# One 1,024-column score tile and one exponential per pair of blocks, in place of two alternating 512-column tiles

## What was changed

The two 512-column buffers `pb[2]` and `pb[3]` become the halves of one buffer `pb23` of 1,024 columns; `pb[3]` is now a view shifted by 512 columns. In the loop over key blocks, two neighbouring segments form a pair: both score matmuls go into the halves of `pb23`, one exponential reads all columns of the pair, and both O matmuls of a pair come one pair later. A head has 24 pairs: 16 of two segments and 8 of one. The S matmuls of every pair write the same `pb23`.

```diff
-    pb = [P.psum(f"pb{i}", 128, 512) for i in range(8)]
+    pb = [P.psum(f"pb{i}", 128, 512) for i in range(2)]
+    pb23 = P.psum("pb23", 128, 1024)
+    pb.append(pb23)
+    pb.append(ColShift(pb23, 512))
+    pb += [P.psum(f"pb{i}", 128, 512) for i in range(4, 8)]
...
+class ColShift:
+    def __init__(self, buf, off):
+        self.buf = buf
+        self.off = off
+    def __getitem__(self, idx):
+        rs, cs = idx
...
+            cs = slice((cs.start or 0) + self.off, (cs.stop or 0) + self.off)
...
+        return self.buf[rs, cs]
...
     def stage_jloop(bloc, n):
         qt, kt, vt = qtd[n % 2], ktd[n % 2], vtd[n % 2]
-        segs = []
+        pb23 = ctx["pb23"]
+        prs = []
         for jb in range(NT_B):
             i0 = 128 * jb
...
+            for base in (0, 1024):
+                if i0 < base + 1024:
+                    prs.append((jb, base, max(i0, base)))
...
-        LAGS = 2
-        for idx in range(nseg + LAGS):
-            if LAGS <= idx < nseg + LAGS:
-                jb, q4, ci, nw = segs[idx - LAGS]
-                PT = PTd[(idx - LAGS) % 2]
-                opv = pb[4 + q4][0:65, (ci % 512):(ci % 512) + nw]
-                mm(P, opv, ..., PT.sub(0, 128, ci, ci + nw), ...)
+        npr = len(prs)
+        for idx in range(npr + 1):
+            if 1 <= idx:
+                jb, base, c0 = prs[idx - 1]
+                PT = PTd[(idx - 1) % 2]
+                for q4 in (2 * (base // 1024), 2 * (base // 1024) + 1):
...
+                    opv = pb[4 + q4][0:65, (ci % 512):(ci % 512) + (ce - ci)]
+                    mm(P, opv, ..., PT.sub(0, 128, ci, ce), ...)
-            if idx < nseg:
-                jb, q4, ci, nw = segs[idx]
+            if idx < npr:
+                jb, base, c0 = prs[idx]
                 i0 = 128 * jb
                 PT = PTd[idx % 2]
-                spv = pb[2 + idx % 2][0:128, 0:nw]
-                mm(P, spv, ...)
-                act(P, PT.sub(0, 128, ci, ci + nw), spv, AF.Exp, ...)
-                if ci == i0:
+                for q4 in (2 * (base // 1024), 2 * (base // 1024) + 1):
...
+                    spv = pb23[0:128, (ci - base):(ce - base)]
+                    mm(P, spv, ...)
+                act(P, PT.sub(0, 128, c0, base + 1024),
+                    pb23[0:128, (c0 - base):1024], AF.Exp, ...)
+                if c0 == i0 and i0 >= base:
                     tt(P, PT.sub(0, 128, i0, i0 + 128),
                        PT.sub(0, 128, i0, i0 + 128), sb["tri01"].full, ...)
```

More of the change, by code:

```diff
@@ L505, in build_prog @@
     sb["bpool"] = P.sbuf("bpool", 128, 14336, BF16)
-    pb = [P.psum(f"pb{i}", 128, 512) for i in range(8)]
+    pb = [P.psum(f"pb{i}", 128, 512) for i in range(2)]
[3 more added lines that the diff above has]
+    pb += [P.psum(f"pb{i}", 128, 512) for i in range(4, 8)]
+    ctx_pb23 = pb23
     dma(P, "sync", sb["consts_sb"].full, io["consts"].full, tag="pre.c")
@@ L512, in build_prog @@
     P.n_preload = 3
-    return dict(P=P, io=io, sc=sc, sb=sb, pb=pb, side=[])
+    return dict(P=P, io=io, sc=sc, sb=sb, pb=pb, pb23=ctx_pb23, side=[])
+class ColShift:
[4 more added lines that the diff above has]
+        rs, cs = idx
+        if isinstance(cs, slice):
+            cs = slice((cs.start or 0) + self.off, (cs.stop or 0) + self.off)
+        else:
+            cs = cs + self.off
+        return self.buf[rs, cs]
 class Alloc:
@@ new lines, in stage_jloop @@
+        npr = len(prs)
[4 more added lines that the diff above has]
+                for q4 in (2 * (base // 1024), 2 * (base // 1024) + 1):
+                    ci = max(c0, 512 * q4)
+                    ce = 512 * (q4 + 1)
+                    if ci >= ce:
+                        continue
+                    opv = pb[4 + q4][0:65, (ci % 512):(ci % 512) + (ce - ci)]
+                    mm(P, opv,
+                       View(vt.buf, 0, 128, vt.c0 + 65 * jb, vt.c0 + 65 * (jb + 1)),
+                       PT.sub(0, 128, ci, ce),
+                       start=(jb == 0), stop=(jb == min(4 * q4 + 3, NT_B - 1)),
+                       tag=f"p3.O{bloc}.{n}.{jb}.{ci}")
+            if idx < npr:
+                jb, base, c0 = prs[idx]
@@ L1209, in stage_jloop @@
                 i0 = 128 * jb
                 PT = PTd[idx % 2]
-                spv = pb[2 + idx % 2][0:128, 0:nw]
[L1212 to L1216, removed]
-                if ci == i0:
+                for q4 in (2 * (base // 1024), 2 * (base // 1024) + 1):
+                    ci = max(c0, 512 * q4)
+                    ce = 512 * (q4 + 1)
+                    if ci >= ce:
+                        continue
+                    spv = pb23[0:128, (ci - base):(ce - base)]
+                    mm(P, spv, View(kt.buf, 0, 65, kt.c0 + i0, kt.c0 + i0 + 128),
+                       View(qt.buf, 0, 65, qt.c0 + ci, qt.c0 + ci + (ce - ci)),
+                       start=True, stop=True, tag=f"p3.S{bloc}.{n}.{jb}.{ci}")
@@ L1218, in stage_jloop @@
+                act(P, PT.sub(0, 128, c0, base + 1024),
+                    pb23[0:128, (c0 - base):1024], AF.Exp,
+                    tag=f"p3.E{bloc}.{n}.{jb}.{base}")
+                if c0 == i0 and i0 >= base:
                     tt(P, PT.sub(0, 128, i0, i0 + 128),
```

## What the kernel has to compute

```python
# layer 0: x = x + attention_over_features(layernorm(x)) * silu(fp4_ffn(layernorm(x)))
# layer 1:
xn = layernorm(x)
q, k, v = (proj(xn, W, b) for W, b in ((Wq, bq), (Wk, bk), (Wv, bv)))   # 16 heads of 64
scores = einsum('bhqd,bhkd->bhqk', q, k) / sqrt(64)
scores = where(k_pos > q_pos, -inf, scores)                             # causal
s = softmax(scores) @ v  ->  @ Wo.T + bo
x = x + s * silu(xn @ sign(weight).T)
```

## Where the time went without the edit

| | before |
|---|---|
| time, median of 2 runs | 8942.36 us (8893.44 to 8991.27) |
| time of the profiled execution | 8896.01 us |
| span of the profiled execution, slowest core | 8894.5 us (cores 8861.0 to 8894.5) |
| TensorE matmuls busy | 3920.9 us (44%) |
| VectorE busy | 3880.9 us (44%) |
| ScalarE busy | 2236.5 us (25%) |
| GpSimd busy | 2105.4 us (24%) |
| mean granted TensorE clock, slowest core | 0.638 |
| chain that ended last | TensorE 30%, VectorE 24%, issue 22%, ScalarE 9% |

### One profiled run, no edit

How to read it: one execution, slowest core, us unless ns; L and a number is a source line. 1 busy time by engine, 2 the same in 40 slices (tenths; PEclk the granted TensorE clock), 3 DMA queues, 4 the chain that set the end, 5 groups by cost and what they waited for, 6 DMA issues and landing times.

```text
span 8894.5 us, 76502 instructions; the slowest of 8 cores (8861.0 to 8894.5 us)
## 1 busy us (share of the span) xinstructions
PE 3920.9 (44%) x17838; PEld 1617.5 (18%) x17838; DVE 3880.9 (44%) x5057; ACT 2236.5 (25%) x3312; POOL 2105.4 (24%) x1004
## 2 busy tenths in 40 slices
PE   0222230356322622222224934555565557666666
PEld 0111110234110310100011424211221232111112
DVE  4445531642656155565554243333334422433444
ACT  2222221333322211121111100133333221333332
POOL 2333331540644144444443011100000001000000
PEclk8666665678665865665567967755555567555556
DMA  4111113234231421111115832501111114111114
GB/s 117 49 49 45 50 32 79 88 98 120 104 98 70 142 61 47 44 49 47 47 44 140 232 109 82 146 19 28 30 24 31 30 49 105 38 41 31 34 41 137
DMA packets 618335, 628.49 MB, mean 71 GB/s; under 512 B 511516, under 2 KB 512156, under 8 KB 608678
## 3 DMA queue, kind: packets, MB, share of 16 engines
q1 hardware_dynamic: 560742, 385.81, 17.7%
q0 software_dynamic: 57152, 237.80, 7.4%
HBM read 286.65 MB, written 237.76 MB: 59 GB/s over the span
## 4 chain that ended last, share of the span: by engine, by line
PE 30%; DVE 24%; issue 22%; ACT 9%; POOL 7%; DMA 6%; SPq 1%; DVEq 0%; ACTq 0%; POOLq 0%
PE pb L384 30%; POOL fpool L333 6%; ACT fpool L349 6%; DVE fpool L322 4%; DVE fpool L363 3%; DVE fpool L373 3%; DVE fpool L405 3%; DVE fpool L333 3%; DVE bpool L405 2%; DVE fpool L321 2%; ACT apool L349 2%; DMA qf<-bpool 1%; POOL bpool L405 1%; DVE apool L333 1%; SPq L308 1%
## 5 line engine op out<-in xcount | busy, mean ns | idle before, releaser
L384 PE MATMUL pb<-wpool,bpool 128*128 128x512 bf16 (+1 forms) x7040 | 1721.5, 410 | 2108.8 <-DVE fpool L333 1215.8
L333 POOL TENSOR_TENSOR fpool<-fpool 128x1408 f32<-128x1408 f32 (+2 forms) x452 | 1662.4, 3697 | 1720.6 <-DVE fpool L321 1544.8
L349 ACT ACTIVATE fpool<-fpool 128x1024 f32<-128x1024 f32 (+6 forms) x881 | 1015.8, 1198 | 3307.2 <-DVE fpool L405 2084.1
L384 PEld LDWEIGHTS pb<-wpool,bpool 128*128 128x128 bf16 x7040 | 729.7, 106 | 3074.2 <-issue 2498.4
L384 PE MATMUL pb<-apool 128*65 128x512 bf16 (+7 forms) x2560 | 1088.1, 555 | 439.6 <-DVE apool L333 328.7
L322 DVE TENSOR_SCALAR fpool<-fpool 128x1408 f32<-128x1408 f32 (+7 forms) x1076 | 835.7, 817 | 136.1 <-ACT fpool L349 119.3
L384 PE MATMUL pb<-bpool,wpool 128*128 128x128 bf16 x6144 | 525.3, 257 | 744.5 <-DVE bpool L321 332.1
L349 ACT ACTIVATE apool<-pb 128x512 bf16<-128x512 f32 (+3 forms) x1280 | 668.5, 533 | 588.1 <-PE pb L384 579.4
L405 DVE TENSOR_TENSOR bpool<-fpool 128x1408 bf16<-128x1408 f32 (+2 forms) x140 | 349.8, 2528 | 1012.5 <-POOL fpool L333 1012.5
L363 DVE TENSOR_REDUCE fpool<-fpool 128x88 f32<-128x1408 f32 (+5 forms) x302 | 515.4, 1721 | 561.0 <-ACT fpool L349 346.8
L384 PEld LDWEIGHTS pb<-bpool,wpool 128*128 128x128 bf16 x6144 | 475.0, 117 | 818.6 <-issue 802.5
(11 more groups left out here) (69 smaller groups left out, 2148.8 us busy)
## 6 DMA issues: line engine op xcount, KB each, us to landing
gate_s<-fpool POOLq DMA_DIRECT2D x32, 1408.0 KB, 6.0
fpool<-gate_s SPq DMA_DIRECT2D x32, 1408.0 KB, 6.3
hq<-bpool POOLq DMA_DIRECT2D x32, 704.0 KB, 3.4
fpool<-x_in SPq DMA_DIRECT2D x16, 1024.0 KB, 6.4
xn_tm<-fpool POOLq DMA_DIRECT2D x16, 1024.0 KB, 4.6
xn_bf<-bpool POOLq DMA_DIRECT2D x32, 512.0 KB, 3.9
fpool<-xn_tm SPq DMA_DIRECT2D x32, 512.0 KB, 3.7
s_tm<-fpool POOLq DMA_DIRECT2D x32, 512.0 KB, 3.8
```

The costliest lines, as they stand in the source:

```text
L333: return e.tensor_tensor(dap, aap, bap, _op)
L349: return e.activation(_d.ap, _s.ap, _f, **kw)
L384: return e.matmul(_o.ap, _l.ap, _r.ap, start=_st, stop=_sp)
```

## Measured

The kernel now needs 11.5% more time.

The kernel takes 9,940.93 us (median of 11 runs, 9,902.58 to 10,024.69) against 8,894.10 us before (median of 10 runs): the ratio is 1.1151, with a 95% interval of 1.1100 to 1.1203. It is slower by about 11.5%.

What follows compares the result with a forecast made beforehand. TensorE and ScalarE taking turns were to bound the loops: 830 us over 32 heads, plus 80 us for norms and division, on top of the kernel before, gave 9,800 us, between 9,600 and 9,950.

Steps and rivals of the forecast that it cites:

- The main cause: In the loop over key blocks, TensorE and ScalarE take turns where they overlapped before; 26 us in each of 32 heads.
- The loop as a plain sum: One head's loop over key blocks adds up all its parts, some 64 us for 38.5; 830 us if all lie on the path.
- An exponential costs 0.17 us and 0.83 ns a column: ScalarE's exponentials in a head's loop: fixed cost plus cost per column, 18.6 us over 24 pairs.
- All that the merging saves: In a head's loop, the wide exponentials save only sixteen fixed costs of ScalarE, 2.8 us.
- The stretches between loops: Norms and division share the merged buffer; four small matmuls must finish before their first copy: 2 to 3 us a head, 80 us.
- The same merging in the first layer's attention: First layer's attention: merged banks cost little, since TensorE waits there for other engines; no figure given.
- The strongest way to the other side: Clock rises to 2.4 GHz, 14.5 us a head less; first batch's loops hide: about 9,080 us; within 2% had chance 0.04.

## Looking back

### Why the prediction was right, and where it missed

**The main cause was named and holds.** With one score tile, and the value matmuls O of a pair queued one pair behind and ahead of the next score matmuls S on TensorE, TensorE and ScalarE (the exponential E) take turns. A head's loop went from 37.7 to 61.6 us at an unchanged clock of 0.50 with unchanged matmul work; over 32 heads that is 775 us of the 1,002 us that core 7 gained. With conflicts kept per bank, a second score tile and O two pairs behind, the wide exponentials kept, the loop took 30 to 34 us and the kernel 8,736 us, 0.9785 of the kernel before. So neither the pairs nor the wide exponential are what costs; what costs is that nothing is left to overlap.

**The forecast of 9,800 us with a range to 9,950 held the 9,941 us, near its edge.** The steps:

- *The loop as a plain sum of S, E, O, drains, waits and masks, some 64 us for 38.5.* Right in kind, and 61.6 us measured. The first pair's S and E, some 2.2 us (0.85 of columns, 0.2 of drain, 0.14 of wait, 1.02 of E), were summed in, though they run ahead of the first mask, from which the 38.5 us were counted. That overstates the loss by about 70 us over the heads; 775 us were measured for the 830 predicted.
- *An exponential costs 0.17 us and 0.83 ns a column, which gives 1.02 us for 1,024.* Measured 1,024 ns, so the read across two banks has no price of its own here. The Trainium skill, "ScalarE: Activation LUTs", Rules for kernel authors, budgets about 0.3 us, for an activation whose bias is a pointer operand, and 0.83 ns an element. The trace agrees on the slope; its fixed part was smaller, 0.17 us.
- *All that the merging saves is sixteen fixed costs a head.* ScalarE's exponentials went from 668.5 to 595.4 us on the slowest core, 73 us for 512 instructions fewer, somewhat less than the 90 us of the sum (32 times 2.8); where two of 512 columns ran back to back they took 1.08 us and not twice 0.60. The saving was far outweighed. ScalarE stood idle for 44 of the 61.6 us of a loop, and with the exponentials split again in the one-tile loop, the loop became 5.6 us shorter.
- *The stretches between loops grow by 2 to 3 us a head.* The mechanism was right and the term too small: 4.6 us, from 43.0 to 47.6, some 140 us over all heads for the 80 predicted. With conflicts kept per bank the stretch went back to 42.9.
- *The same merging in the first layer's attention costs little, since TensorE waits there for other engines.* This step failed: 95 us, from 582.6 to 677.8. It held for the first ten of the stage's 32 tiles, 34.2 us each before and after, where VectorE and GpSimd have the most work. In the next 21 they have little, TensorE was busy for 198 of 238 us, and a tile went from 11.3 to 15.7 us: a 128-column product and its eviction by ScalarE alternated over two banks and now follow one another, one every 0.79 us instead of two (3.0 us a tile), and the granted clock fell from 0.95 to 0.82 (1.4 us a tile). With conflicts kept per bank the stage took 584 us.
- *The strongest way to the other side: bigger batches raise the clock to 2.4 GHz, and the first batch's loops hide.* Neither came. The loops after stayed at a granted clock of 0.50, the 1.2 GHz level, and a loop of the first batch took 61.5 us as well.

The loop's term was some 55 us too large, the stretches' some 60 too small, and 95 us of the first layer were missing. These partly cancel, so that the total came within 1.5%, inside a range that ended 9 us higher, is in part luck.

**Most of the loop's loss hangs on the place of O in the queue.** With one tile kept and S recorded ahead of O, the loop took 41.1 us and the kernel 9,301 us: 20 of the 24 us went, since O and the mask then run under the next exponential. The last 3 us over the loop before stay; S and E still alternate on one tile. A second tile with O left where the change puts it was not run, so its worth by itself is not shown. The Trainium skill, "PSUM — Partial Sum Buffer", Summary: rules for kernel authors, says to let an engine read one bank while a matmul writes another (or at least another quadrant), and to guard by bank. The runs agree and give it a price here: guards by the whole 1,024-column buffer cost about 250 us outside the loop, and one tile in place of two banks by turns, in the order that the change chose, some 24 us a head.

### What to carry to other kernels

Before merging two buffers into one wide tile, write down which instruction may run beside which afterwards: if the consumer of a tile and its next producer are the only work left, the time becomes their sum, and a saved fixed cost is small beside the overlap that is lost (here 2.2 against 24 us a loop). Widen the tile only if a second wide tile fits and the follow-up work lags far enough behind to fill the wait; here the merged exponential stood in a kernel 2% faster than before that way and 11.5% slower without. Look for every other user of a buffer whose conflict rule gets coarser, and judge a stage part by part: an engine that waits for others in one part can set the pace in the next.

### What the runs showed of the hardware

Of loops with the same overlap some had a higher granted clock and others did not. With two wide tiles one loop of 30.0 us had a mean granted clock of 0.67, part of it at the level of 2.4 GHz, and another of the same work had 0.50 and took 33.8 us; of the 32 loops of core 0, 21 had 0.50. In the loops shown of the kernel before and of the one-tile kernels it was 0.50 throughout. What decides between the two kinds of loop was not tested. In the later tiles of the first layer's attention it went the other way, from 0.95 to 0.82, when TensorE's share of busy time fell from 83% to 71%.

One activation that reads 1,024 columns across two banks took 1.02 us, two of 512 columns back to back 1.08 us, and two of 512 that TensorE keeps apart twice 0.60 us.
